# A third accumulating DMA for the state sum, and the middle stage's products at later slots

**Trace summary.** How to read it: one execution, slowest core, us unless ns; L and a number is a source line. 1 busy time by engine, 2 the same in 40 slices (tenths; PEclk the granted TensorE clock), 3 DMA queues, 4 the chain that set the end, 5 groups by cost and what they waited for, 6 DMA issues and landing times.

```text
span 554.3 us, 7914 instructions
## 1 busy us (share of the span) xinstructions
PE 432.5 (78%) x2465; PEld 335.4 (61%) x2465; DVE 423.7 (76%) x745; ACT 410.3 (74%) x788; POOL 405.4 (73%) x445
## 2 busy tenths in 40 slices
PE   1726445657579988989889988977897998998986
PEld 0414124225356876677757775866676786887876
DVE  2067988987977799797989799979998887855420
ACT  4498862868199867986798859885977878975663
POOL 3354984788487978796898688878987797786433
PEclk9957557689689999998999989999999999999999
DMA  7661167046504560345215530554154134231000
GB/s 210 201 263 44 31 176 247 4 96 162 200 1 89 142 229 2 78 124 189 88 41 143 170 126 8 147 158 165 22 134 135 37 79 115 76 57 22 20 11 11
DMA packets 20411, 58.89 MB, mean 106 GB/s; under 512 B 2033, under 2 KB 13345, under 8 KB 14737
## 3 DMA queue, kind: packets, MB, share of 16 engines
q1 hardware_dynamic: 16240, 41.60, 21.6%
q0 software_dynamic: 4128, 16.78, 15.2%
HBM read 39.24 MB, written 2.36 MB: 75 GB/s over the span
## 4 chain that ended last, share of the span: by engine, by line
POOL 52%; issue 21%; PE 9%; DVE 8%; DMA 6%; ACT 3%; SPq 1%; POOLq 0%; DVEq 0%; ACTq 0%
POOL hC L894 23%; POOL xs L882 11%; DMA hC<-hC 5%; POOL rstd L872 4%; PE pO L440 3%; PE pG L380 2%; DVE hs L778 2%; POOL hC L902 2%; POOL delta L935 2%; PE pH L430 2%; POOL reld L931 2%; POOL xs L909 1%; POOL ysum L906 1%; POOL vare L869 1%; POOL xs L917 1%
## 5 line engine op out<-in xcount | busy, mean ns | idle before, releaser
L894 POOL TENSOR_TENSOR hC<-hs,hC 128x512 f32<-128x512 f32 (+1 forms) x144 | 173.9, 1233 | 51.6 <-DVE hs L778 51.3
L778 DVE TENSOR_TENSOR_SCAN hs<-dA,pBC 128x512 f32<-128x512 f32 (+1 forms) x128 | 146.0, 1141 | 0.2
L440 PEld LDWEIGHTS pO<-m2w,hm 128*128 128x128 f32 x1024 | 122.2, 192 | 13.2 <-issue 12.1
L440 PE MATMUL pO<-m2w,hm 128*128 128x128 f32 x1024 | 127.2, 276 | 2.3 <-ACT ym L519 1.9
L430 PE MATMUL pH<-x3T,m1wp 128*128 128x512 f32 (+1 forms) x432 | 116.5, 407 | 15.8 <-ACT hm L615 15.7
L882 POOL TENSOR_TENSOR xs<-xs,ym 128x512 f32<-128x512 f32 (+1 forms) x72 | 88.5, 1229 | 34.2 <-ACT ym L519 27.0
L673 DVE TENSOR_TENSOR pBC<-u,pBC 128x512 f32<-128x512 f32 (+1 forms) x144 | 89.8, 624 | 15.7 <-PE pBC L412 15.3
L430 PEld LDWEIGHTS pH<-x3T,m1wp 128*128 128x128 f32 x432 | 76.9, 198 | 36.1 <-ACT hm L615 19.5
L412 PE MATMUL pBC<-bc,sel 96*128 96x512 bf16 (+1 forms) x144 | 57.7, 402 | 47.5 <-DVE hs L778 47.4
L499 ACT ACTIVATE dA<-delta,negA 128x512 f32<-128x512 f32 (+1 forms) x144 | 84.8, 663 | 0.1
L615 ACT ACTIVATE hm<-pH 128x512 f32<-128x512 f32 (+1 forms) x144 | 71.9, 548 | 12.4 <-PE pH L430 11.5
(11 more groups left out here) (101 smaller groups left out, 692.2 us busy)
## 6 DMA issues: line engine op xcount, KB each, us to landing
hC<-crows SPq DMA_DIRECT2D x28, 1024.0 KB, 4.7
hC<-hC POOLq DMA_DIRECT2D x14, 1024.0 KB, 6.9
hC<-crows SPq DMA_DIRECT2D x8, 512.0 KB, 3.9
hC<-hC POOLq DMA_DIRECT2D x4, 512.0 KB, 5.1
out<-xs SPq DMA_DIRECT2D x7, 256.0 KB, 5.2
hid<-in_moe_w SPq DMA_DIRECT2D x1, 1024.0 KB, 6.3
m2w<-in_moe_w SPq DMA_DIRECT2D x1, 1024.0 KB, 8.3
ym<-in_conv_rows SPq DMA_DIRECT2D x1, 512.0 KB
```

Of the source, the lines that this page charges most:

```text
L440: last = nc.tensor.matmul(tok(pO, j), hm[:, (e % 2) * FE + f, j * P:(j + 1) * P], m2w[:, e, f, :], start=(f == 0), stop=(f == FE - 1))
L778: nc.vector.tensor_tensor_scan(hs[:, n % R_H, 0:length(scan)], dA[:, n, 0:length(scan)], wide(B_bank(scan, n), scan), carry[:, n:n + 1] if ...
L894: nc.gpsimd.tensor_tensor(hC[:, n, 0:length(scan)], hs[:, n % R_H, 0:length(scan)], hC[:, n, 0:length(scan)], ALU.mult).then_inc(hC_done, 1)
```

**Old kernel.**

| | before |
|---|---|
| time, median of 3 runs (us) | 555.26 (554.74 to 556.87) |
| profiled execution: its own time / span (us) | 556.06 / 554.3 |
| TensorE matmul busy (us, share) | 432.5 (78%) |
| VectorE busy | 423.7 (76%) |
| ScalarE busy | 410.3 (74%) |
| GpSimd busy | 405.4 (73%) |
| chain of waits by engine | GpSimd 52%, issue 21%, TensorE 9%, VectorE 8%, DMA 6%, ScalarE 3% |
| mean granted TensorE clock | 0.91 |

**Reference program.**

```python
def mamba_block(x):                       # x: (8, 512, 128)
    h = layernorm(layernorm(x)); xz = h @ in_proj_w.T
    xin, z = split(xz)
    xc = silu(causal_conv8(xin) + conv_b)
    dt, B, C = split(xc @ x_proj_w.T)     # 8, 16 and 16 columns
    delta = softplus(dt @ dt_proj_w.T + dt_proj_b)
    # scan over time, 16 states n per feature
    h[t, n] = exp(delta[t] * A[n]) * h[t-1, n] + delta[t] * B[t, n] * xc[t]
    y[t] = sum_n h[t, n] * C[t, n] + xc[t] * D_param
    x1 = layernorm(x) + (y * silu(z)) @ out_proj_w.T
    x1 = x1 + relu(layernorm(x1) @ w1.T + b1) @ w2.T + b2
    return x + x1
def moe_block(x):                         # 8 experts, 128 -> 256 -> 128
    w = top2_softmax(layernorm(x) @ router_w)
    return x + sum_e w[:, e] * (silu(layernorm(x) @ w1[e]) @ w2[e])
```

**Change tried.** The state sum gets a third accumulating DMA: quarter 0 into 1 and 1 into 2 as before (now issued ahead of the GpSimd product of slots 8 and 12), and in slot 15 the second half of quarter 2 into its first half. VectorE's part becomes one function of four operations in slot 1 of the next round: fold quarter 3, add what the DMAs left in quarter 2, fold once more, add `xc * D`. That is one 128x512 add of the quad kind and one `ysum` add fewer for each unit, and no add is left in slot 15. The chain behind the sum moves: gate on GpSimd from slot 0 to 1, output projection from slot 2 to 4, `x1` and its statistics to slot 4, transposition from slot 6 to 7, feed-forward products one slot later, all four parts of the second feed-forward product in slot 13. The router moves from slot 4 to 3. GpSimd's add of `b2` moves from slot 11 to slot 0 of the next round (not for the first unit). The convolution now runs all its 16 products with the high part first and the 8 with the low part last.

```diff
...
@@ -270,7 +270,7 @@
                         if b >= 1 and q < 2:
                             sp.wait_ge(quad_added[q], 16 * b)
                         elif b >= 1:
-                            sp.wait_ge(ysum_done, 2 * (b - 1) + q - 1)
+                            sp.wait_ge(fold_done if q == 2 else ysum_done, b)
                         sp.dma_start(hC[:, 4 * q:4 * q + 4, 0:length(b)],
                                      crows[b % 2:b % 2 + 1, 4 * q:4 * q + 4, 0:length(b)].broadcast_to([P, 4, length(b)])).then_inc(C_loaded[q], 16)
                 b = i - 3
@@ -290,8 +290,9 @@
         WEIGH_AT = [6, 8, 10, 12, 14, 16, 18, 20]
 
         CONV_AT = (14, 14, 14, 15, 15, 16, 16, 16)
-        FFN_AT = (12, 12, 13, 13)
-        BANK = dict(t1=0, conv=0, bc=0, delta=0, z=0, h3=0, t3=1, router=1, out=1, t2=1, h0=1, h1=1, h2=1, ffn=1)
+        CONV_TERMS = ((0, 0), (1, 0), (0, 1))
+        FFN_AT = (13, 13, 13, 13)
+        BANK = dict(t1=0, conv=0, bc=0, delta=0, z=0, h1=0, t3=1, router=1, out=1, t2=1, h0=1, h3=1, h2=1, ffn=1)
 
         def z_bank(st):
 
@@ -309,12 +310,12 @@
         def _(pe):
 
 
-            turns = [("t3", (1,), EXPERT, 1, x3T_done, 1, 1), ("out", (2,), MIDDLE, 1, x1_done, 1, 1),
-                     ("delta", (3,), FRONT, 0, delta_read, 1, 1), ("router", (4,), EXPERT, 1, rlog_done, 1, 1),
-                     ("z", (5,), FRONT, 0, zs_done, 1, 1), ("t2", (6,), MIDDLE, 1, x2T_done, 1, 1),
-                     ("bc", (7,), FRONT, 0, resid_done, 1, 1), ("h0", (7,), MIDDLE, 1, hid_done, HF, 1),
-                     ("h1", (8,), MIDDLE, 1, hid_done, HF, 2), ("h2", (9,), MIDDLE, 1, hid_done, HF, 3),
-                     ("h3", (10,), MIDDLE, 0, hid_done, HF, 4), ("ffn", FFN_AT, MIDDLE, 1, res_done, 1, 1),
+            turns = [("t3", (1,), EXPERT, 1, x3T_done, 1, 1), ("delta", (3,), FRONT, 0, delta_read, 1, 1),
+                     ("router", (3,), EXPERT, 1, rlog_done, 1, 1), ("out", (4,), MIDDLE, 1, x1_done, 1, 1),
+                     ("z", (5,), FRONT, 0, zs_done, 1, 1), ("t2", (7,), MIDDLE, 1, x2T_done, 1, 1),
+                     ("bc", (7,), FRONT, 0, resid_done, 1, 1), ("h0", (8,), MIDDLE, 1, hid_done, HF, 1),
+                     ("h1", (9,), MIDDLE, 0, hid_done, HF, 2), ("h2", (10,), MIDDLE, 1, hid_done, HF, 3),
+                     ("h3", (11,), MIDDLE, 1, hid_done, HF, 4), ("ffn", FFN_AT, MIDDLE, 1, res_done, 1, 1),
                      ("t1", (12,), NORMS, 0, xnfull_done, 1, 1), ("conv", CONV_AT, NORMS, 0, xc_done, 1, 1)]
             assert [(t[0], t[3]) for t in turns if t[3] != BANK[t[0]]] == []
 
@@ -374,11 +375,12 @@
                         pe.wait_ge(xnhi_done, b + 1)
                         if b == 0:
                             pe.wait_ge(convw_done, 2)
-                    for k, (w, a) in enumerate(((0, 0), (1, 0), (0, 1))):
-                        if part == 0 and k == 2:
+                    for k in range(3 * part, 3 * part + 3):
+                        (w, a), tap = CONV_TERMS[k // KC], k % KC
+                        if k == 2 * KC:
                             pe.wait_ge(xnlo_done, b + 1)
-                        last = nc.tensor.matmul(wide(pg, b), convw[w][:, part, :], xnT[a][:, part:part + length(b)],
-                                                start=(part == 0 and k == 0), stop=(part == KC - 1 and k == 2))
+                        last = nc.tensor.matmul(wide(pg, b), convw[w][:, tap, :], xnT[a][:, tap:tap + length(b)],
+                                                start=(k == 0), stop=(k == 3 * KC - 1))
                     if part == KC - 1:
                         last.then_inc(conv_mm, 1)
                 elif name == "z":
@@ -455,7 +457,7 @@
                     b, m = state_at(st, n + 2)
                     if b is not None:
                         broadcast_B(b, m)
-                    if st[SCAN] is None and n == 2:
+                    if n == 2:
                         experts(st, n)
                     for k, (name, slots, stage, *_) in enumerate(turns):
                         for part, slot in enumerate(slots):
@@ -464,7 +466,7 @@
                                 if part == 0:
                                     wait_bank(i, k)
                                 product(st, name, b, part)
-                    if not (st[SCAN] is None and n == 2):
+                    if n != 2:
                         experts(st, n)
 
             rounds(body)
...
@@ -672,31 +674,20 @@
                 dve.wait_ge(B_mm, b * NS + n + 1)
                 nc.vector.tensor_tensor(wide(B_bank(b, n), b), of(u, b), wide(B_bank(b, n), b), ALU.mult).then_inc(dBx_done, 1)
 
-            SUM_AT = 15
-
-            def sum_pairs(b, q):
-                a = 4 * q
-                dve.wait_ge(hC_done, b * NS + 4 * q + 4)
-                if q == 2:
-                    dve.wait_ge(quad_added[1], 16 * (b + 1))
-                nc.vector.tensor_tensor(hC[:, a:a + 2, 0:length(b)], hC[:, a:a + 2, 0:length(b)], hC[:, a + 2:a + 4, 0:length(b)], ALU.add).then_inc(quad_done, 1)
-
-            def sum_quad(b, q):
-                a = 4 * q
-                dve.wait_ge(quad_done, 2 * b + q - 1)
-                nc.vector.tensor_tensor(hC[:, a, 0:length(b)], hC[:, a, 0:length(b)], hC[:, a + 1, 0:length(b)], ALU.add).then_inc(quarter_done, 1)
-
-            def sum_total(b, q):
-                dve.wait_ge(quarter_done, 2 * b + q - 1)
-                if q == 2:
-                    if b >= 1:
-                        dve.wait_ge(out_mm, b)
-                    nc.vector.scalar_tensor_tensor(out=wide(ysum, b), in0=of(xc, b), scalar=vec[:, V_D:V_D + 1],
-                                                   in1=hC[:, 4 * q, 0:length(b)], op0=ALU.mult, op1=ALU.add).then_inc(ysum_done, 1)
-                else:
-                    dve.wait_ge(ysum_done, 2 * b + q - 2)
-                    nc.vector.tensor_tensor(wide(ysum, b), wide(ysum, b), hC[:, 4 * q, 0:length(b)],
-                                            ALU.add).then_inc(ysum_done, 1)
+            def sum_states(b):
+                nt = length(b)
+                dve.wait_ge(hC_done, b * NS + NS)
+                nc.vector.tensor_tensor(hC[:, 12:14, 0:nt], hC[:, 12:14, 0:nt], hC[:, 14:16, 0:nt], ALU.add).then_inc(last_done, 1)
+                dve.wait_ge(last_done, b + 1)
+                dve.wait_ge(quad_added[2], 16 * (b + 1))
+                nc.vector.tensor_tensor(hC[:, 12:14, 0:nt], hC[:, 12:14, 0:nt], hC[:, 8:10, 0:nt], ALU.add).then_inc(fold_done, 1)
+                dve.wait_ge(fold_done, b + 1)
+                nc.vector.tensor_tensor(hC[:, 12, 0:nt], hC[:, 12, 0:nt], hC[:, 13, 0:nt], ALU.add).then_inc(pair_done, 1)
+                dve.wait_ge(pair_done, b + 1)
+                if b >= 1:
+                    dve.wait_ge(out_mm, b)
+                nc.vector.scalar_tensor_tensor(out=wide(ysum, b), in0=of(xc, b), scalar=vec[:, V_D:V_D + 1],
+                                               in1=hC[:, 12, 0:nt], op0=ALU.mult, op1=ALU.add).then_inc(ysum_done, 1)
 
             def router_head(b):
                 dve.wait_ge(router_mm, b + 1)
@@ -761,9 +752,8 @@
                     if b is not None:
                         drive(b, m)
 
-                    if middle is not None and n == 3:
-                        dve.wait_ge(x1_done, middle + 1)
-                        statistics(2, middle, wide(x1, middle))
+                    if middle is not None and n == 5:
+                        gather(2, middle)
                     if norms is not None and n == 4:
                         gather(0, norms)
                     if middle is not None and n == 15:
@@ -779,8 +769,14 @@
                                                      wide(B_bank(scan, n), scan),
                                                      carry[:, n:n + 1] if goes_on(scan) else 0.0,
                                                      ALU.mult, ALU.add).then_inc(scan_done, 1)
-                    if middle is not None and n == 3:
-                        gather(2, middle)
+                    if middle is not None and n == 4:
+                        dve.wait_ge(out_mm, middle + 1)
+                        if middle >= 1:
+                            dve.wait_ge(xx_done, middle)
+                            dve.wait_ge(norm_done[2], middle)
+                        nc.vector.tensor_tensor(wide(x1, middle), of(xa, middle), wide(pG[BANK["out"]], middle), ALU.add).then_inc(x1_done, 1)
+                        dve.wait_ge(x1_done, middle + 1)
+                        statistics(2, middle, wide(x1, middle))
                     if n == 5 and expert is not None:
                         router_tail(expert)
                     if n == 8 and front is not None:
@@ -791,25 +787,14 @@
                     for b, e in experts_at(WEIGH_AT, n, st):
                         if e not in ACT_WEIGHS:
                             weigh(b, e)
-                    if n == 0 and middle is not None:
-                        sum_quad(middle, 2)
```

(70 more changed lines are left out.)

**After the run.** New time over old: 1.0789, so slower.

| | before | after |
|---|---|---|
| time, median (us) | 556.07 | 599.54 (598.67 to 602.06) |
| ratio | | 1.0789 (95% interval 1.0743 to 1.0835) |
| span of the profiled execution (us) | 554.3 | 600.1 |
| VectorE busy / idle (us) | 423.7 / 130.6 | 416.6 / 183.5 |
| mean granted TensorE clock | 0.91 | 0.865 |

The account below looks back on a forecast made before the run. The prediction took VectorE's and GpSimd's waits at round boundaries as one stall. Boundary gains of 8 to 18 us, less about 2 at the end, were to bring 556.07 to 545 us, range 532 to 557.

Parts of the forecast that it names:

- VectorE's wait for the DMA goes: Slot 15: VectorE scans the next unit's states 0 and 1 while DMAs run; 3.5 us of naive gain per full boundary.
- At a boundary, slot 2 starts at about 321.6, where it was 320.7, earlier if x3T comes earlier: Slot 1: VectorE waits for x3T, then four adds take 3.8 us; any gain depends on x3T coming earlier.
- The first boundary, which has no x3T yet, gains some 4.5 us: First boundary of rounds: without x3T to wait for, it gains some 4.5 us.
- Both together leave 0.5 to 2 us for each of seven full boundaries; sum 8 to 18 us: Full boundaries: TensorE's 1.79 us convolution loss goes, GpSimd's b2 add (1.3 us) leaves its full stretch; sum includes first boundary.
- The other side: x3T not earlier: slot 2 starts 1 us later in eight rounds, later projection lengthens tail 2 us: 565 us; slower 0.14.

**Why the prediction was wrong.**

The main cause of the loss is two moves, each of which costs about 20 us: VectorE's sum of the states, now one block in slot 1 of a round, and the later slots of the products behind it. The new sum alone, with everything behind it in its old slot, takes 574 us for 556. The later slots alone, with the old sum, take about 578 (573 to 583). Both together take 599.5. The order of the convolution (ratio 1.0018) and the moved b2 add (1.0011) cost nothing.

- **"VectorE's wait for the DMA goes": right, and worth little.** The 24.0 us are gone, but VectorE's idle time as a whole grew from 130.6 to 183.5 us. In a full round the 3.5 us of DMA wait became waits for TensorE and ScalarE at the same boundary: with the new sum alone 1.3 us for a broadcast, 1.4 for an expert's product and 3.7 for x3T, the transposed input of router and experts. VectorE only arrived early at operands that the other engines set the time of. This the prediction had seen for x3T, not for the other two.

- **"At a boundary, slot 2 starts at about 321.6, where it was 320.7, earlier if x3T comes earlier": right in kind, and nearly nothing came of it.** ScalarE's x3T did come 2 us earlier, counted from scan 15. The four adds, priced at 3.8 us, took 4.6, since the first took 1.84 for 1.22. At the boundary looked at scan 2 (VectorE scans state n in slot n of a round) started 16.7 us after scan 15 (320.93 to 337.62), before 17.05 (304.15 to 321.20). Over the five boundaries between whole sequences that have an x3T it is 79.8 us for 82.0, so 0.4 each.

- **"The first boundary, which has no x3T yet, gains some 4.5 us": wrong.** From scan 15 to scan 2 it took 17.2 us, before 15.8. VectorE waited 1.85 us for GpSimd's last product, which now stands behind the issue of the third DMA, and 1.57 for that DMA, and one of its adds took 4.70 us.

- **"Both together leave 0.5 to 2 us for each of seven full boundaries; sum 8 to 18 us": this is the step that failed.** It gave the boundaries a gain that came to 2.2 us at five of them and was more than lost at the first and the last two: all eight together took 123.9 us, before 121.0. And its account stopped at the start of slot 2 and put the rest of the round at no change. It was the rest that changed. Over the nine units, scan 2 to scan 5 took 101.2 us for 71.4, and scan 5 to scan 15 269.2 for 259.3. In the round looked at, scan 2 to scan 5 took 14.6 us (337.62 to 352.21), before 9.0 (321.20 to 330.17), and 6.0 of it are two waits: 2.9 us for the router, which the change brings from slot 4 to 3, and 3.1 for the output projection, which it takes from slot 2 to 4.

- **Where VectorE stops matters as much as how long.** Before, it stopped in slots 15 and 0 (305.3 to 311.9 and 313.1 to 318.9 us at one boundary), while TensorE had the convolution and then an expert's products to run, up to 318.2; it stood idle for 1.9 us. Now the wait for x3T and the four adds stand together in slot 1, and TensorE, whose next broadcast needs scan 2, has only one expert's products left: it stood idle for 4.3 us. The change itself had taken the projection out of slot 2. Behind that, its granted clock was 0.50 for 10 us, with the router at 3.34 us (1.80 in a round at full clock) and the projection at 1.91 (1.05). The Trainium skill ("TensorE: Matmul & The Clock Gate", section "Part 1: The HAM clock gate") gives the array an idle state at 1.2 GHz and a busy one at 2.4; the trace agrees, with the products at nearly twice their time behind the idle stretch. With the new sum alone TensorE still stood idle for 4.4 us in slot 2, there for the gate that follows the sum. That the place of the stop is what makes the new sum cost 18 us is argued from these rows; no run changes the place alone.

- **The clock has a share, not the whole.** Repeating one expert's products, so that TensorE worked on in slot 2, brought 599.5 down to 584.2 us; scan 2 to scan 5 then took 84.9 us in all, for 101.2 in the changed kernel and 71.4 before. Filling the second idle stretch too gave a clock of 1.00 from the second round to the sixth, but still 587.0 us. In the first four rounds that gave back 13.4 of 22.3 us, the larger part. So at least 15 us are the clock's. The nearly 30 that stay are in part waits that the order makes at full clock (8.9 us in the first four rounds); how much of the rest is the repeated work itself stays open.

- **Single corrections don't undo it.** With the router alone back in slot 4 the kernel took 596.5 us. With the sum ahead of x3T it took 586.2, 13 us less, and TensorE's idle stretch moved to the expert's products that read x3T (16.9 us in all).

- **The other side was seen and priced too low.** The prediction's way to a loss, 1 us per round and 2 us in the tail (565 us), had the start of slot 2 and the tail as its terms. From the last scan to the end the change lost 5.4 us (58.9 for 53.5). The boundaries lost 2.9 us in all, and the rounds 2 to 9 us each, for the most part between scan 2 and scan 5, where products had been moved next to their readers.

What stays open: how the 22 us of the later slots divide among the projection, the second norm and the feed-forward. They were moved back together only. Nor were the gate in slot 1 and the expert's products first in slot 2 tried alone; both runs that put one half back kept them, so their cost, if any, is counted in both halves.

**What to carry to other kernels.**

When engines run fixed programs by slots, a wait that is taken away on one engine shows up at the next operand that another engine sets the time of. Follow the engine through the whole round, not to the next boundary, and ask for each product that is moved later how much time is left between it and its reader. If an engine has to stop, let it stop where its partners have work that doesn't need it; and try the parts of such a change one by one, since here the two costly parts add up to nearly the whole.

**What was not expected of the hardware.**

TensorE was granted 0.50 of its clock for 10 us behind an idle stretch of 4.3 us. In the kernel before, an idle stretch of 1.9 us at the same place was followed by only 4 us at a mean of 0.58. Keeping TensorE at work with repeated products, about 3 us for each whole sequence, was worth more than it cost: 15 us less in all.
